# Graph attention over a sparse adjacency on 8 cores: where the empty places of the gather lists point, and where the cell numbers enter the packing products

### What does this kernel compute?

```python
h = jnp.maximum(_layernorm(x, axis=-1), 0.0)              # x: (8192, 128) float32
# GNN layer, adj: (8192, 8192) int32 of zeros and ones, P(edge i,j) = 0.000488 * w[i] * w[j], w falling as 1/sqrt
g = h @ W                                                 # W: (128, 128)
e = leaky_relu((g @ a_src)[:, None] + (g @ a_dst)[None, :], 0.2)
valid = (adj > 0) & (g.sum(axis=1) != 0)[None, :]
att = softmax(where(valid, e, NEG), axis=1); att = where(valid, att, 0)
L = valid.sum(axis=1); top = att.max(axis=1)
attention = where(att >= 1e-4, att, 0) * L[:, None]
attention = where((top > 1e-4)[:, None], attention, 0)
out = x + elu(g + attention @ g)
```

### What was edited?

Three things change. First, an empty place of a list no longer gets index 0. A column of its own in `chosen` holds 64 x partition, and a filled place has 64 x partition taken from its number before the sum, so that the sum is the neighbour's number for a filled place and 64 x partition for an empty one. Second, the products with `cell_no` (two per tile, 3 x 512) are left out for the eight light tiles: the masks write only partitions 0 to 126, partition 127 of ring slots 1 to 7 is filled once by DMA with the cells' numbers (high part and low part in slots 1 and 5, ones in the others), and partition 127 of the packing weights holds what multiplies them (256, 1, half the sum of the bits, then zeros). Third, tile 0 keeps its product with `cell_no` and has weights of its own (`heavy_w`). These small DMAs, eight in all, are issued by ScalarE ahead of its first mask. Functions for masks on VectorE and GpSimd, which nothing called, are dropped.

```diff
@@ buffers
-        cell_w = sb("cell_w", [3, len(SIGNS), P], BF16)
+        cell_w = sb("cell_w", [3, P], BF16)
-        chosen = sb("chosen", [P, MAX_CHUNK, MAX_SLOTS])
+        chosen = sb("chosen", [P, MAX_CHUNK, 1 + MAX_SLOTS])
+        less_spare = sb("less_spare", [P, 1])
+        heavy_w = work[:, 0:P].bitcast(BF16).rearrange("p (k r) -> p k r", r=P)
+        cell_row = work[0:1, P:P + PACK * P // 2].bitcast(BF16).rearrange("p (k r) -> p k r", r=P)
@@ GpSimd
+            pool.memset(cell_w[:, :], HALF_BITS[HEAVY_COLS // CELLS]).then_inc(filled, 1)
+            pool.memset(cell_row[:, 0, :], float(SPLIT)).then_inc(row_filled, 1)
+            pool.memset(cell_row[:, 1, :], 1.0).then_inc(row_filled, 1)
+            pool.memset(cell_row[:, 2, 0:SPARE], HALF_BITS[PACK]).then_inc(row_filled, 1)
+            pool.memset(cell_row[:, 2, SPARE:P], 0.0).then_inc(row_filled, 1)
+            pool.memset(cell_row[:, 3:PACK, :], 0.0).then_inc(row_filled, 1)
...
+            pool.iota(chosen[:, :, 0], pattern=[[0, MAX_CHUNK]], base=0, channel_multiplier=N // P,
+                      allow_small_or_imprecise_dtypes=True).then_inc(edges_ready, 1)
+            pool.iota(less_spare[:, :], pattern=[[0, 1]], base=0, channel_multiplier=-(N // P),
+                      allow_small_or_imprecise_dtypes=True).then_inc(edges_ready, 1)
@@ ScalarE
             act.wait_ge(ident_ready, 1)
+            for k in range(HEAVY_COLS // CELLS):
+                nc.scalar.activation(heavy_w[:, k, :], ident[:, :], ACT.Copy, scale=float((CELLS << k) // 2)).then_inc(pack_ready, 1)
             for k in range(PACK):
-                nc.scalar.activation(pack_w[:, k, :], ident[:, :], ACT.Copy, scale=float((CELLS << k) // 2)).then_inc(pack_ready, 1)
+                nc.scalar.activation(pack_w[0:SPARE, k, :], ident[0:SPARE, :], ACT.Copy, scale=float((CELLS << k) // 2)).then_inc(pack_ready, 1)
+            act.wait_ge(row_filled, 5)
+            act.dma_start(pack_w[SPARE:P, :, :], cell_row[:, :, :]).then_inc(cells_in, 16)
+            act.wait_ge(pack_ready, HEAVY_COLS // CELLS + PACK + 2)
+            for slot in range(1, RING):
+                last_row = mask_ring[SPARE:P, slot, :].rearrange("p (k c) -> p k c", c=CELLS)
+                numbers = cell_no[0:2, :] if (slot - 1) % QUARTERS == 0 else cell_no[2:3, :].unsqueeze(1).to_broadcast([1, QC // CELLS, CELLS])
+                act.dma_start(last_row, numbers).then_inc(cells_in, 16)
...
-                nc.scalar.activation(mask_ring[:, q % RING, :], adj_ring[:, q % RING, :], ACT.Sign,
-                                     bias=neg_half[:, 0:1]).then_inc(act_mask, 1)
+                rows = slice(0, SPARE if t else P)
+                nc.scalar.activation(mask_ring[rows, q % RING, :], adj_ring[rows, q % RING, :], ACT.Sign,
+                                     bias=neg_half[rows, 0:1]).then_inc(act_mask, 1)
@@ VectorE, pick
-                o.then(nc.vector.tensor_tensor(chosen[:, 0:count, 0:S], less_slot[:, first:first + count, 0:S],
+                o.then(nc.vector.tensor_tensor(chosen[:, 0:count, 1:S + 1], less_slot[:, first:first + count, 0:S],
                                                L[:, :, S:S + 1].to_broadcast([P, count, S]), ALU.is_equal))
                 o.settle()
-                o.then(nc.vector.tensor_tensor(chosen[:, 0:count, 0:S], chosen[:, 0:count, 0:S], L[:, :, 0:S], ALU.mult))
+                o.then(nc.vector.scalar_tensor_tensor(chosen[:, 0:count, 1:S + 1], L[:, :, 0:S], less_spare[:, 0:1], chosen[:, 0:count, 1:S + 1],
+                                                      ALU.add, ALU.mult))
                 o.settle()
-                    nc.vector.tensor_reduce(idx[:, e0:e0 + count], chosen[:, 0:count, 0:S], AX, ALU.add).then_inc(picked, 1)
+                    nc.vector.tensor_reduce(idx[:, e0:e0 + count], chosen[:, 0:count, 0:S + 1], AX, ALU.add).then_inc(picked, 1)
@@ TensorE
-            pe.wait_ge(pack_ready, PACK + 2)
+            pe.wait_ge(pack_ready, HEAVY_COLS // CELLS + PACK + 2)
...
+                if q == 1:
+                    pe.wait_ge(cells_in, 16 * RING)
...
-                    if c == 0:
-                        nc.tensor.matmul(bank, cell_w[:, sign, :], of_bank(cell_no[:, :], bk), start=True, stop=False)
+                    if t == 0:
+                        nc.tensor.matmul(bank, cell_w[:, :], of_bank(cell_no[:, :], bk), start=True, stop=False)
                     for k in range(QC // CELLS):
-                        last = nc.tensor.matmul(bank, pack_w[:, c * (QC // CELLS) + k, :],
-                                                of_bank(mask_ring[:, q % RING, k * CELLS:(k + 1) * CELLS], bk), start=False,
+                        last = nc.tensor.matmul(bank, pack_w[:, c * (QC // CELLS) + k, :] if t else heavy_w[:, k, :],
+                                                of_bank(mask_ring[:, q % RING, k * CELLS:(k + 1) * CELLS], bk),
+                                                start=(t > 0 and c == 0 and k == 0),
                                                 stop=(t == 0 or c == QUARTERS - 1) and k == QC // CELLS - 1)
```

More of the change, by code:

```diff
@@ L42 @@
 QC = N // QUARTERS
-MASKERS = {t: "A" if t == 0 else "AAAA" for t in range(NTILE)}
 RING = 8
@@ L56 @@
 EXP_OFF = (127 + 10) * CELLS
+HALF_BITS = [float(sum(CELLS << k for k in range(n)) // 2) for n in range(PACK + 1)]
 EXP_MASK = 0x7F800000
@@ L168, in build @@
         cell_no = sb("cell_no", [3, CELLS], BF16)
-        SIGNS = sorted({(t == 0, tuple(c for c, m in enumerate(MASKERS[t]) if m == "A")) for t in range(NTILE)})
-        cell_w = sb("cell_w", [3, len(SIGNS), P], BF16)
+        cell_w = sb("cell_w", [3, P], BF16)
         part_no = sb("part_no", [P, 1], I32)
@@ L301, in build @@
         pack_ready = sem("pack_ready")
+        row_filled = sem("row_filled")
+        cells_in = sem("cells_in")
         chunk_ready = sem("chunk_ready")
@@ L319, in build @@
         act_mask = sem("act_mask")
-        dve_mask = sem("dve_mask")
-        pool_mask = sem("pool_mask")
         packed_ready = sem("packed_ready")
@@ L423, in quarter_no @@
             return 1 + (t - 1) * QUARTERS + c if t else 0
-        def quarter_at(q):
-            return ((q - 1) // QUARTERS + 1, (q - 1) % QUARTERS) if q else (0, 0)
-        MASK_SEM = {"A": act_mask, "V": dve_mask, "G": pool_mask}
         def wait_mask(eng, q):
-            t, c = quarter_at(q)
-            kind = MASKERS[t][c]
-            eng.wait_ge(MASK_SEM[kind], sum(MASKERS[quarter_at(i)[0]][quarter_at(i)[1]] == kind for i in range(q + 1)))
+            eng.wait_ge(act_mask, q + 1)
         def wait_adj(eng, q):
@@ L535, in _ @@
             pool.memset(cell_no[:, :], 1.0).then_inc(filled, 1)
[L536 to L539, removed]
+            pool.memset(cell_w[:, :], HALF_BITS[HEAVY_COLS // CELLS]).then_inc(filled, 1)
[4 more added lines that the diff above has]
+            pool.memset(cell_row[:, 3:PACK, :], 0.0).then_inc(row_filled, 1)
+            n = 3
             pool.wait_ge(filled, n)
@@ L542, in _ @@
                       base=0, channel_multiplier=0, allow_small_or_imprecise_dtypes=True).then_inc(filled, 1)
-            pool.memset(cell_w[0:2, :, :], 1.0).then_inc(filled, 1)
+            pool.memset(cell_w[0:2, :], 1.0).then_inc(filled, 1)
             pool.iota(part_no[:, :], pattern=[[0, 1]], base=0, channel_multiplier=1).then_inc(chunk_ready, 1)
@@ L548, in _ @@
                       base=0, channel_multiplier=0, allow_small_or_imprecise_dtypes=True).then_inc(pack_ready, 1)
-            pool.memset(cell_w[0:1, :, :], float(SPLIT)).then_inc(pack_ready, 1)
+            pool.memset(cell_w[0:1, :], float(SPLIT)).then_inc(pack_ready, 1)
             pool.memset(before[:, :], 1.0).then_inc(filled, 1)
@@ L593, in own_rest @@
                 pool.tensor_scalar(res[:, :, :], x_own[:, :, :], 1.0, -1.0, ALU.mult, ALU.add).then_inc(res_ready, 1)
[L595 to L598, removed]
             def gather(j):
@@ L622, in finish @@
                 pool.tensor_tensor(out_sb[rows, t, :], pos[rows, b, :], expu[rows, b, :], ALU.add).then_inc(out_ready, 1)
-            in_order(POOL_ORDER, {"own": own_rest, "mask": make_mask, "gather": gather, "root": roots, "finish": finish})
+            in_order(POOL_ORDER, {"own": own_rest, "gather": gather, "root": roots, "finish": finish})
         @block_ctx.scalar
@@ L768, in _ @@
             o = Order(dve, vchain)
[L770 to L774, removed]
             def own_stats(_):
@@ L1023, in _ @@
             o.settle()
-            in_order(VECTOR_ORDER, {"mask": make_mask, "own": own_stats, "keys": take_keys, "decode": decode, "bounds": take_bounds, "rank": rank, "pick": pick,
+            in_order(VECTOR_ORDER, {"own": own_stats, "keys": take_keys, "decode": decode, "bounds": take_bounds, "rank": rank, "pick": pick,
                                     "stats": stats, "z": take_z, "max": row_max, "keep": keep, "elu": elu, "flags": flags})
@@ L1138, in pack @@
                 wait_mask(pe, q)
```

(6 more changed lines are left out.)

### What does the profiler show before the change?

The page is one execution under the profiler, slowest core; times in us unless marked ns, Lnnn a source line. Parts: engine busy times, 40 slices in busy tenths (PEclk is TensorE's granted clock), DMA queues, the critical chain, the costliest instruction groups (busy, mean ns, idle before and its releaser), DMA issues.

```text
span 193.6 us, 2361 instructions; the slowest of 8 cores (182.7 to 193.6 us)
## 1 busy us (share of the span) xinstructions
PE 119.6 (62%) x544; PEld 63.4 (33%) x546; DVE 117.6 (61%) x592; ACT 116.2 (60%) x173; POOL 70.8 (37%) x128
## 2 busy tenths in 40 slices
PE   0077546667935869305639764888984977896610
PEld 0021111145211233103204422446553755665500
DVE  0048759883856618860525498369889799874060
ACT  6417537699545598228079986499963655674210
POOL 8810006514024677740023770207814076610000
PEclk9999955558585557985675995557899699998755
DMA  5599999999989999999999999642100012101000
GB/s 149 183 322 324 352 353 339 344 323 357 140 306 327 328 334 359 177 255 127 274 337 347 345 240 257 190 207 102 42 17 0 0 35 53 22 21 27 14 21 17
DMA packets 7772, 38.55 MB, mean 199 GB/s; under 512 B 1626, under 2 KB 2778, under 8 KB 3530
## 3 DMA queue, kind: packets, MB, share of 16 engines
q1 hardware_dynamic: 6506, 35.81, 54.3%
q0 software_dynamic: 1248, 2.56, 11.4%
HBM read 37.82 MB, written 0.52 MB: 198 GB/s over the span
## 4 chain that ended last, share of the span: by engine, by line
DMA 59%; DVE 18%; issue 7%; ACT 5%; PE 4%; SPq 2%; POOL 1%; another core or an unknown queue 0%; DVEq 0%; ACTq 0%; POOLq 0%
DMA adj_ring<-adj 59%; ACT mask_ring L638 3%; DVE work L929 2%; DVE work L938 2%; DVE V L798 2%; PE bank L1245 1%; DVE bn L914 1%; DVE work L951 1%; ACT work L678 1%; PE bank L1251 1%; SPq L481 1%; DVE diag L959 1%; DVE pos L971 1%; PE bank L1232 1%; DVE mv L917 1%
## 5 line engine op out<-in xcount | busy, mean ns | idle before, releaser
L638 ACT ACTIVATE mask_ring<-adj_ring,neg_half 128x2048 bf16<-128x2048 int32 x33 | 65.6, 1997 | 46.7 <-DMA adj_ring<-adj 42.9
L1149 PE MATMUL bank<-mask_ring,pack_w 128*128 128x512 bf16 x132 | 54.1, 549 | 28.0 <-ACT mask_ring L638 28.0
L604 POOL DMA_INDIRECT work<-x,idx x39 | 40.1, 1027 | 47.1 <-DVE idx L908 34.9
L1149 PEld LDWEIGHTS bank<-mask_ring,pack_w 128*128 128x128 bf16 x132 | 12.4, 118 | 54.3 <-ACT mask_ring L638 35.3
L798 DVE MAX8 V<-bank 128x8 f32<-128x64 f32 (+2 forms) x72 | 15.6, 281 | 13.9 <-issue 8.3
L613 POOL TENSOR_TENSOR root<-var,power 128x3 f32<-128x3 f32 (+2 forms) x13 | 11.4, 881 | 32.6 <-DVE var L921 32.5
L661 ACT ACTIVATE work<-work,less_mean,root 128x128 f32<-128x128 f32 x39 | 16.2, 480 | 3.4 <-POOL less_mean L616 3.3
L1222 PE MATMUL bank<-xT,w_z 128*128 128x384 f32 (+2 forms) x26 | 15.1, 672 | 0.0
L1147 PE MATMUL bank<-cell_no,cell_w 3*128 3x512 bf16 x18 | 9.5, 530 | 9.0 <-ACT mask_ring L638 9.0
L1232 PE MATMUL bank<-diag,work 127*128 127x127 f32 (+2 forms) x78 | 12.4, 298 | 2.3 <-DVE work L951 1.5
L1232 PEld LDWEIGHTS bank<-diag,work 127*128 127x128 f32 x78 | 11.5, 213 | 5.2 <-issue 2.4
(11 more groups left out here) (152 smaller groups left out, 201.7 us busy)
## 6 DMA issues: line engine op xcount, KB each, us to landing
adj_ring<-adj SPq DMA_DIRECT2D x32, 1024.0 KB, 27.6
adj_ring<-adj_heavy SPq DMA_DIRECT2D x1, 1024.0 KB, 6.6
work<-x,idx POOLq DMA_INDIRECT x39, 7.0
x_own<-x_rows SPq DMA_DIRECT2D x1, 576.0 KB, 18.3
out<-x_own SPq DMA_DIRECT2D x7, 63.5 KB
w_sb<-w SPq DMA_DIRECT2D x1, 64.0 KB, 5.8
out<-x_own SPq DMA_DIRECT2D x1, 59.0 KB
a_sb<-a SPq DMA_DIRECT2D x2, 0.5 KB, 7.1
```

Of the source, the lines that this page charges most:

```text
L604: pool.indirect_dma_start(out=G[:, e, :], out_offset=None, in_=x[:, :], in_offset=bass.IndirectOffsetOnAxis(ap=idx[:, e:e + 1], axis=0), b ...
L638: nc.scalar.activation(mask_ring[:, q % RING, :], adj_ring[:, q % RING, :], ACT.Sign, bias=neg_half[:, 0:1]).then_inc(act_mask, 1)
L1149: last = nc.tensor.matmul(bank, pack_w[:, c * (QC // CELLS) + k, :], of_bank(mask_ring[:, q % RING, k * CELLS:(k + 1) * CELLS], bk), start ...
```

### How fast was the old version?

| What | Value |
|---|---|
| time, median of 3 (range) | 195.12 us (194.55 to 196.47) |
| the profiled execution | 196.38 us |
| its span on the slowest core (core 4) | 193.6 us |
| spans of the eight cores | 182.7 to 193.6 us |
| busy: PE / DVE / ACT / POOL | 119.6 / 117.6 / 116.2 / 70.8 us |
| HBM read | 37.82 MB |
| DMA queues q1 (plain loads) / q0 (gathers) | 35.81 MB, 54.3% / 2.56 MB, 11.4% of 16 engines' span |

### Faster or slower?

The kernel now needs 8.0% less time.

The changed kernel takes 180.77 us (median of 4 runs, 178.86 to 181.61) where the kernel before, on the same chip, takes 195.8 us (194.55 to 196.94). The ratio is 0.920, with a 95% interval of 0.901 to 0.939. The sum had given 185.5 us with a range of 180 to 191. Every ratio with an interval compares only executions outside the slower state, in which one die lags at a lower granted clock, so it can differ a little from the quotient of the medians beside it, and for the last kernel of the experiments it rests on one such execution of ten.

The account below looks back on a forecast made before the run. The prediction took adjacency loading through 16 full DMA engines, slowed by empty places all fetching row 0, to bound the kernel. Terms -9 - 1 - 0.5 + 1 = -9.5 us gave 185.5 us, range 180 to 191.

Parts of the forecast that it names:

- The sum: Whole kernel: -9 - 1 - 0.5 + 1 = -9.5 us, from 193.6 to 185.5 us predicted.
- The loading stage sets the time: Adjacency loading, up to 124.8 of 193.6 us: bound by how fast 16 busy DMA engines move bytes.
- I count 9 us: Adjacency loading: gain kept from 13.5 us lost in slow stretches, allowing for loads running out and empty places still fetched.
- 13.5 us: Adjacency loading: 2.8, 6.5 and 4.2 us lost in three slow stretches against an estimated undisturbed 335 GB/s.
- the third stretch: Adjacency loading: 14.0 us at 234 GB/s, losing 4.2 us, part of it put down to loads running out.
- the discount: Adjacency loading: only 9 us counted of the 13.5 us lost in slow stretches.
- The tail: Some 69 us of dependent work behind the last load: moves earlier with it, about 1 us shorter through quicker gathers.
- The products and the start: Sixteen products dropped: 8.5 us of TensorE, perhaps 0.5 us gained; ScalarE's first mask about 3 us later, some 1 us lost.
- The way to the other side: Small transfers delay the second pack, loads stall, short rows of any address are slow: 198 us; slower by over 1% 0.05.

Follow-up runs that it names:

- the last kernel of the experiments: The changed kernel with the empty place of partition p fetching row 64 x (p mod 4), against the kernel before: 197.05 us, ratio 0.992 (0.984 to 0.999).

### Why the forecast held, and where its sizes were off

**The cause of the gain.** The kernel became faster because the empty places of the gather lists no longer fetch one and the same row. With that part alone in the kernel before, the time was 182.98 us against 198.4 us, ratio 0.922 (0.910 to 0.934), and the whole change gives 0.920. With everything of the change but all empty places on one row again, the ratio was 1.000 (0.993 to 1.007) for row 0 and 0.986 (0.976 to 0.997) for row 4096. The gathers move the same 2.56 MB in all of them, but their queue took 19.3 us of the 16 DMA engines' time before and 10.4 us after, in the mean of the cores. The loads of the adjacency go through the same engines: in a window behind a tile's last lists the gathers took 40.7% of them for 0.39 MB. The last mask ended at 124.3 to 126.2 us, in the mean of the cores, in the three kernels with a row for each partition, and at 138.0 to 140.5 us in the kernel before and with one other row or four rows for all.

**The loading stage sets the time, and its rate had holes.** This step held. The forecast read 141, 186 and 234 GB/s behind the gathers of each tile's last lists as the work of descriptors on one address, since the rate was still 353 GB/s while nine gathers were being issued and fell behind the last of them. After the change the rate is 325 to 341 GB/s in every window of the stage, and the last mask ends 13.7 us earlier (138.0 to 124.3 us, mean of eight cores), with 50.5 and 50.1 us behind it.

**The size: the step that was off was "I count 9 us".** On core 4, the slowest, three stretches of low rate had given 13.5 us, and 9 us were kept, as part of the third stretch was taken for loads running out and as empty places still have to be fetched. Reckoned over the whole time from 10 us to the last load of the chain, the loss of core 4 against 335 GB/s was 13.7 us, and none is left after the change. The third stretch was a hole like the others: on the slowest core the slices from the third to the last load never fall under 310 GB/s now. Empty places with rows of their own still cost something, but little: in a window with 362 gather packets the gathers took 9.6% of the engines' time for 0.75 of 9.84 MB (7.6%), and the rate there was still 328 GB/s. So the discount was the mistake, on the core where the stretches were read.

**What 13.5 us does not explain.** In the mean of the cores the same loss was 10.8 us (6.0 us on the least affected), while the last load of the chain came 15.3 us earlier. Nearly all of the other 4.5 us is no speed-up: the chain that ended last leaves the loads 1.5 MB earlier (after 33.7 instead of 35.2 MB), and 1.5 MB at 335 GB/s are 4.5 us. The last mask moved by 13.7 us, so some 3 us more were won in the last loads, behind that wait. On core 4 that wait moved by 21.4 us (124.8 to 103.4 us), from 14.0 us of better rate and 2.6 MB less to wait for, which are 7.6 us. That the 13.5 us of one core lie near the 13.7 us by which the last mask moved in the mean of all is in part luck.

**The tail.** The work behind the last load of the chain was to move with it and get 1 us shorter by quicker gathers and 0.5 us by the products. It moved with it. It was 68.8 us and is 70.0 us in the mean of the cores, but it begins 1.5 MB earlier in the loads. Behind the last mask it was 50.5 us and is 50.1 us. The 1.5 us do not show in either.

**The products and the start.** The forecast set 8.5 us of TensorE against waits and kept 0.5 us, and set 1 us against it for a first mask that starts 3 us late. With this part alone, all empty places still on row 0, TensorE became 7.5 us less busy in the mean of the cores (119.5 to 112.0 us), and the time stands at 1.000 (0.993 to 1.007) of the kernel before. In the whole change the first mask starts 4.0 us later (6.9 to 10.9 us in the mean). TensorE waited 28.7 us ahead of the pack products even then, mostly for masks, so here shorter work in front of a wait bought nothing; and loads into seven of the ring's eight slots had been issued when the first mask started, so the loads went on. Both fit that result; how much each of the two is worth by itself was not measured.

**The sum.** 9.5 us were forecast and 15 us measured (195.8 to 180.77 us). The time stands near the lower end of the range (180 to 191) mostly because of the discount: without it the sum would have been 14 us. The way to the other side, slow stretches from short rows of any address and 198 us, is out, as rows of different addresses give 0.920 and, side by side, 0.915. The engines' time says the same: short rows of different addresses took 0.096 x 30 x 16 / 0.75 = 61 us of an engine per MB in a window after the change, the loads beside them 0.903 x 30 x 16 / 9.09 = 48 us. Before, in a window behind the last lists, it was 0.407 x 15 x 16 / 0.39 = 250 against 57 us.

**What stays open.** That empty places on a shared row slow the kernel is shown; why they do is not, as the experiments count time and not requests inside the memory. Whether the number of places on a row counts or the number of rows, was not separated. Whether the places of one core collide with each other, or with the same row of the other cores' copies, was not tried, nor by what part of the memory they are held.

### What carries over to other kernels?

A padding index is not free: give the padded places of a gather different rows, one for each partition, and not a common dummy; here it made no difference whether the rows lay 512 bytes or 32 KB apart. Some 900 of the 4992 places here are empty (an estimate: 8192 x 8192 x 0.000488 is about 32,800 edges, a core has an eighth), and pointing them elsewhere was worth 8% of the kernel. Read the loading rate in slices rather than as a mean: in these traces a DMA share near 1 with a low GB/s meant that something small in bytes held the engines, and the share of each queue in that window named it. On the core where they were read the time of such holes, 13.5 us, was what closing them gave (14.0 us); taking a third off was the error. The cores differ (6.0 to 13.7 us of loss), so read more than one. And compare stages by a mark that is the same work in both kernels, as the last mask is, for the chain can leave a stage earlier without the stage being shorter.

### What did the runs show of the hardware that was not expected?

The cost of shared rows does not fall in proportion to the number of rows. Against the kernel before on the same chip (one row, row 0): all 128 partitions on another row 0.986; 32 partitions on each of four rows 0.989 in blocks (a quotient of medians) and 0.992 in turn; four partitions on each of 32 rows 0.935; one per row 0.915 with 512 bytes between rows and 0.920 with 32 KB. A cost that falls with the number of rows would have put four rows in blocks at about 185 us, and they took 195.8 us. It hardly moved between 128 and 32 places per row and had mostly gone at four. The time of the gather queue, mean of the cores, says the same: 19.3 to 21.4 us, 18.9 to 20.3 us, 12.6 us, and 10.4 to 11.2 us with one per row.

One gather packet (2.56 MB / 1248 = 2 KB, so four rows of 512 bytes) took 0.52 us of an engine in the mean of a window with shared rows, and 0.13 us in one without. Since the loads go through the same 16 engines, gathers of 64 KB slow megabyte loads that have nothing to do with them: in the window before, 0.39 MB of gathers took 40.7% of the engines and the loads' 2.42 MB got 57.2%, and all engines together moved 188 GB/s.
